# Local attention scored in pairs of heads over 64 rows, roots by Ln and Exp, the band zeroed by GpSimd after the exponential

## The chip, the cores and the metric

The kernel runs on the 8 cores of one Trainium2 chip. The metric is the time of one execution on the device in microseconds, that of the slowest core. Each core has its own engines: TensorE (PE in the profile, with PEld for its weight loads), VectorE (DVE), ScalarE (ACT), GpSimd (POOL) and SyncE (SP), which here issues the DMAs.

## The reference

The input x is (4, 1024, 256) in float32, four sequences of 1024 tokens. The operations, cut to what matters:

```
x = x + 0.5 * ffn(layernorm(x))     # two layers, weights l = 0, 1
x = x + attention(layernorm(x))     # causal, 16 heads of 16
x = x + 0.5 * ffn(layernorm(x))     # the same two layers again

layer l of ffn:
  q, k, v = split(shift(x) @ wqkv)             # 8 heads of 64
  q = q / max(norm(q), 1e-12) * q_scale ; k alike ; rotary with xpos
  s = (8 * q) . k      # query i sees keys j of its own and the previous
                       # window of 128, with i - 128 <= j <= i
  x = x + softmax(s) @ v @ wo
  h = shift(x); h = (h - mean) / sqrt(var + 1e-5) * ln_g + ln_b
  a, g = split(h @ w1 + b1)                    # 682 columns each
  x = x + (a * gelu(g)) @ w2 + b2
```

`shift` takes the second half of the columns from the token before. All is float32, and products must keep nearly that accuracy.

## The kernel before

**Work split.** Two cores share a sequence. Each computes on 8 tiles of 128 tokens and writes five of them, tiles 3 to 7. The tokens are ordered so that the tiles ahead of the written ones hold what local attention needs (EDGE is 3, and at tile 2 the band has a mask of its own, `band_edge_T`). There are four local passes, two layers before the global attention (8 tiles each) and two after (6, of which the first gives keys only, and 5). That makes 27 tile steps n, 26 of them full. The global attention goes over query tile pairs p = 1 to 3.

**Exact products.** A float32 operand is split into a high part, rounded to the float32r form that TensorE reads, and a low part, the rest. `product` (L883) adds three matmuls, hi by hi, hi by lo and lo by hi. The splits are made by ScalarE (a copy that rounds) and by VectorE or GpSimd (a subtraction).

**Stages and order.** Each engine runs a fixed list of stages, written out by hand in `ORDER`. A name like C.3.1 is stage C of tile step 3, part 1. Every engine runs its list strictly in order and waits on semaphores; `work` (4 banks), `st` (3 banks, `st_ps`) and `ov` (1 bank, `o_ps`) are the PSUM banks that pass between them.

**A tile step in local attention.** H transposes the shifted tile, A1 makes q, k and v, ScalarE copies them out (L1192, L1185), and rotary and scales follow on VectorE and GpSimd (L1710 to L1726). AN takes the inverse norms of 8 q heads and 8 k heads, on GpSimd: a floor (L1733) and a power of -0.5 (L1735). AM multiplies by them (L1746). A2 transposes q and k for four heads at a time, so that a head's 64 columns stand on rows. From there come, per half of the heads: `qA` (high part of q on rows 0 to 63, copied again to rows 64 to 127, L1201 and L1205), `kA` (high part of k above, low part below, L1201, L1467), and `qB` and `kB` (low part of q with negated maxima, and high part of k with a selector, L1465, L1753 and L1213). S makes rough scores from the high parts, one matmul a head over 128 rows of which q's second half meets k's low part (L939). VectorE takes the row maxima, M transposes them (L893), and ScalarE writes them negated into `qB` (L1213). C makes the exact scores, transposed, keys on rows: a matmul of the band mask with the identity (L963), kA by qA (L964), kB by qB (L965). The query tiles are the key tile's own and the next, 256 columns. ScalarE takes the exponential (L1228), PV sums with v (L979, L981).

**The rest of a step.** D1 and D2 project by wo (E: layer norm, whose reciprocal root `rstd` is a power on GpSimd, L1759). F takes hidden chunks of 128 columns; for chunk 5, the tail of 42, g and a are two products. ScalarE takes gelu (L1274), VectorE multiplies by a, G splits (L1285 on ScalarE, L1777 on GpSimd), and Z is the second product. In global attention U makes rough scores (L1053), CC exact ones (L1081) with the causal mask by identity matmuls (L1085), ScalarE the exponentials (L1372), PP the sums with v (L1101). Its products already go two heads at a time, each over 64 of the 128 rows. WS splits the weights of a pass as they land, high part on ScalarE, low part on VectorE.

## Time and profile before

| | before |
|---|---|
| time, median of 3 runs | 934.25 us |
| lowest, highest | 890.33, 961.26 us |
| profiled execution | 892.03 us |
| its span, slowest core | 890.2 us |
| spans of the 8 cores | 883.0 to 890.2 us |
| mean granted TensorE clock of the cores | 0.954 to 0.967 |
| DMA, over the span | 28.39 MB, 32 GB/s |

The profile shows one execution, on its slowest core. Its span is counted from the first to the last instruction, and its time has 1.8 us more. Busy times of engines overlap, so they don't add up to the span. Matmuls overlap with one another too: the time from one start to the next is shorter than the length of one. "Idle before" a group is the time that the engine had nothing running just ahead of it, with what ended the wait behind the arrow.

### The profile page before, as it was taken

To read this page: it belongs to the slowest core of one execution; us is meant where nothing else is said; L and a number is where in the kernel's file an instruction comes from. 1 tells how busy PE (TensorE), PEld (TensorE's weight loads), DVE (VectorE), ACT (ScalarE), POOL (GpSimd) and SP (SyncE) were. 2 spreads that over 40 slices of the span, in tenths; PEclk is the share of its full clock that TensorE was granted. 3 is DMA by queue.
4 is the path that set the end of the run, shared out by engine and by line. 5 is a ranking of instruction groups with operands and counts; after the bars stand their busy time and mean duration, and the time that the engine had idled before them with its cause. 6 is when DMAs were issued, how large, how long until landed. Compare 5 with 4: busy or idle time off the path is not lost. (4 is left out here: it accounts for less than half of the span.)

```text
span 890.2 us, 17916 instructions; the slowest of 8 cores (883.0 to 890.2 us)
## 1 busy us (share of the span) xinstructions
PE 785.8 (88%) x5884; PEld 649.2 (73%) x5884; DVE 584.4 (66%) x1431; ACT 568.0 (64%) x1045; POOL 476.9 (54%) x606
## 2 busy tenths in 40 slices
PE   1668999999998998997899989888889998889987
PEld 1446889889887988995675544444778987778987
DVE  7787786556569777357667868732886645687432
ACT  2546677776777777755364665778557965675752
POOL 5796566385668276649732600062585246963241
PEclk9878999999999999998899969999999999998998
DMA  6530000200102102001000000120200201101000
GB/s 170 132 67 7 12 14 7 66 17 15 38 20 57 46 10 57 5 4 40 0 19 1 2 7 2 54 63 2 81 13 10 64 13 42 34 3 35 8 13 24
DMA packets 46427, 28.39 MB, mean 32 GB/s; under 512 B 27787, under 2 KB 42242, under 8 KB 46338
## 3 DMA queue, kind: packets, MB, share of 16 engines
q1 hardware_dynamic: 46338, 27.24, 12.0%
q8 instruction: 51, 0.84, 0.4%
q14 instruction: 38, 0.31, 0.1%
HBM read 23.10 MB, written 0.66 MB: 27 GB/s over the span
## 5 line engine op out<-in xcount | busy, mean ns | idle before, releaser
L1777 POOL TENSOR_TENSOR actT_lo<-act,actT_hi 128x256 fp32r<-128x256 f32 (+3 forms) x84 | 59.6, 713 | 101.9 <-ACT actT_hi L1285 101.7
L1372 ACT ACTIVATE a_probs<-st_ps 128x512 f32<-128x512 f32 x144 | 78.4, 598 | 36.5 <-PE st_ps L1081 20.6
L885 PE MATMUL work_ps<-hnT_hi,w_hi 128*128 128x256 f32 (+3 forms) x336 | 96.3, 288 | 1.7 <-issue 1.1
L887 PE MATMUL work_ps<-hnT_hi,w_lo 128*128 128x256 f32 (+3 forms) x336 | 94.7, 283 | 0.0
L886 PE MATMUL work_ps<-hnT_lo,w_hi 128*128 128x256 f32 (+3 forms) x336 | 94.2, 281 | 0.0
L1726 POOL TENSOR_TENSOR by_cos<-by_cos,by_sin 128x512 f32<-128x512 f32 x53 | 69.3, 1309 | 45.0 <-DVE by_sin L1448 44.8
L1621 DVE TENSOR_REDUCE top_of_block<-work_ps 128x1 f32<-128x512 f32 (+3 forms) x128 | 68.2, 584 | 20.6 <-PE work_ps L1053 11.3
L1735 POOL TENSOR_TENSOR inv<-inv,minus_half 128x16 f32<-128x16 f32 (+1 forms) x27 | 78.4, 2905 | 2.2
L981 PE MATMUL o_ps<-v,probs 128*128 128x65 f32 x416 | 78.3, 277 | 0.7 <-ACT probs L1228 0.7
L964 PE MATMUL st_ps<-qA,kA 128*128 128x256 f32 (+1 forms) x216 | 76.8, 357 | 0.0
L885 PE MATMUL work_ps<-wqkv_hi,hT_hi 128*128 128x512 f32 x160 | 70.1, 438 | 7.5 <-DVE hT_lo L1430 5.8
L1481 DVE CUSTOM_DVE_ANT_0 work_ps<-work_ps,band 128x256 f32<-128x256 f32 (+1 forms) x176 | 68.3, 439 | 12.4 <-PE work_ps L939 11.5
L1526 DVE SCALAR_TENSOR_TENSOR act<-work_ps,b,act 128x256 f32<-128x256 f32 (+3 forms) x84 | 38.4, 461 | 55.1 <-PE work_ps L887 31.9
L979 PE MATMUL o_ps<-v,probs 128*128 128x65 f32 x368 | 70.9, 275 | 3.4 <-ACT probs L1228 1.7
L1228 ACT ACTIVATE probs<-st_ps 128x512 f32<-128x512 f32 (+1 forms) x108 | 57.8, 558 | 17.1 <-PE st_ps L965 14.7
L886 PE MATMUL work_ps<-wqkv_lo,hT_hi 128*128 128x512 f32 x160 | 65.8, 411 | 0.0
L887 PE MATMUL work_ps<-wqkv_hi,hT_lo 128*128 128x512 f32 x160 | 65.7, 410 | 0.0
L981 PEld LDWEIGHTS o_ps<-v,probs 128*128 128x128 f32 x416 | 62.7, 194 | 1.3 <-ACT probs L1228 0.9
L885 PEld LDWEIGHTS work_ps<-hnT_hi,w_hi 128*128 128x128 f32 (+1 forms) x336 | 60.7, 181 | 3.3 <-issue 1.5
L979 PEld LDWEIGHTS o_ps<-v,probs 128*128 128x128 f32 x368 | 56.8, 194 | 6.5 <-ACT probs L1228 3.7
L886 PEld LDWEIGHTS work_ps<-hnT_lo,w_hi 128*128 128x128 f32 (+1 forms) x336 | 60.5, 180 | 0.9
L965 PE MATMUL st_ps<-qB,kB 128*128 128x256 f32 (+1 forms) x216 | 60.9, 282 | 0.0
(204 smaller groups left out, 2447.7 us busy)
## 6 DMA issues: line engine op xcount, KB each, us to landing
staged<-in_L_ffn_wqkv SPq DMA_DIRECT2D x15, 384.0 KB
staged<-in_L_ffn_w SPq DMA_DIRECT2D x16, 341.0 KB
rot<-in_rope_local SPq DMA_DIRECT2D x27, 128.0 KB, 2.3
x_shift<-x_tok SPq DMA_DIRECT2D x53, 56.0 KB, 1.9
staged<-in_L_ffn_wo SPq DMA_DIRECT2D x8, 256.0 KB
staged<-in_L_ffn_w SPq DMA_DIRECT2D x4, 384.0 KB
res<-in_L_attn_x SPq DMA_DIRECT2D x8, 128.0 KB, 5.1
staged<-in_L_ffn_w SPq DMA_DIRECT2D x4, 256.0 KB
```

The lines of the kernel that those rows point to most:

```text
L885: eng.matmul(to, ahi, bhi, start=(k == 0), stop=False)
L886: eng.matmul(to, ahi, blo, start=False, stop=False)
L887: last = eng.matmul(to, alo, bhi, start=False, stop=(k == len(parts) - 1))
L964: eng.matmul(to, kA[:, h, n % RQ, :], ring_of(qA, h, own, n), start=False, stop=False)
L965: last = eng.matmul(to, kB[:, h, n % RQ, :], ring_of(qB, h, own, n), start=False, stop=True)
L979: eng.matmul(to[:, m, :], probs[:, (n - 1) % 2, h, P:2 * P], v1[:, (n - 1) % VR, h, :], start=True, stop=False)
L981: last = eng.matmul(to[:, m, :], probs[:, n % 2, h, 0:P], v1[:, n % VR, h, :], start=starts(n), stop=True)
L1372: eng.activation(a_probs[:, turn % 2, head, :], st.of(use)[:, :], ACT.Exp).then_inc(st.freed(use), 1)
L1481: last = eng.tensor_tensor_reduce(rough, rough, mask[:, keys], 1.0, MASKED, ALU.add, ALU.max, top[:, n % 2, h:h + 1])
L1621: eng.tensor_reduce(to, work.of(use)[:, 0:tiles * P], AX_X, ALU.max).then_inc(work.freed(use), 1)
L1726: eng.tensor_tensor(by_cos[:, g, :], by_cos[:, g, :], by_sin[:, g, :], ALU.add).then_inc(rope_sem, 1)
L1735: eng.tensor_tensor(inv[:, n % 2, mine, :], inv[:, n % 2, mine, :], minus_half[:, 0:2 * H].rearrange("p (g h) -> p g h", g=2)[:, mine, :], ...
```

## The change

**Heads in pairs.** `qA`, `qB`, `kA` and `kB` go. In their place stand `q_hi`, `q_lo`, `k_hi` and `k_lo`, in which two heads share the 128 rows, an even one above and an odd one below, and `neg_q`, the negated maxima of all heads on few rows. S and C run for a quad of four heads, two calls a tile in place of four. S takes one matmul a head over 64 rows, high part by high part (L958). C takes four a head over 64 rows (L1005): k_hi by q_hi, k_lo by q_hi, k_hi by q_lo, and a selector column, read 128 times, by `neg_q`. The two heads of a pair stand next to one another and write to two banks. One copy (L1297) and one subtraction make all the high and low parts of q, and one each those of k. GpSimd's copies to `kB` go.

**Mask.** Scores aren't masked by sum except at tile 2 (L983, one matmul of 512 columns a bank). Instead stage CZ on GpSimd zeroes, after the exponential, what lies outside the band, with `affine_select` (L1839): one for a pair of heads and a query tile. PV waits for it.

**Roots.** The powers on GpSimd go. ScalarE takes Ln and then Exp of -0.5 times it (L1199, L1201). For the norms GpSimd gives half of the negated sum of squares first (L1819), and puts one step of Newton behind it (stage NR, L1824 to L1830). ScalarE's tables are now loaded by hand, `use_table`, when the function needs another one.

**Other edits.** The weights' low parts go from VectorE to GpSimd but for four. The hidden tail is one product of 64 columns of g and 64 of a, which overlap the chunks beside them (`w2` has zeros there). In global attention the second diagonal key tile takes half the queries in CC and PP, and the causal mask is one matmul a bank. w1's second half comes in two DMAs a piece. And all lists of `ORDER` are new.

In the diff, one row of the new order stands for all of them.

```diff
-        "H.0~1 A1.0.2 A1.0.1 A1.1.2 A1.0.0 H.2 A1.2.2 A1.1.1 A1.1.0 H.3 A2.0.0~1 A1.3.2 S.0.1 S.0.0 S.0.2~3 A1.2.0 M.0 "
+        "H.0~1 A1.0.2 A1.0.0~1 H.2 A1.1.2 A1.2.2 A1.1.0 A2.0.0 A1.1.1 H.3 A2.0.1 A1.3.2 S.0.1 S.0.0 A1.2.0 A2.1.0 M.0 "
...
-                            last = eng.matmul(to, qA[:, h, n % RQ, :], keys, start=True, stop=True)
...
+                                last = eng.matmul(to, q_hi[half_rows(odd), i, n % RQ, :], keys, start=m == 0, stop=m == 1)
...
-                            eng.matmul(bank[:, m, 0:mine.stop], ident_bf[:, :], mask[:, 0:mine.stop], start=True, stop=False)
-                            eng.matmul(to, kA[:, h, n % RQ, :], ring_of(qA, h, own, n), start=False, stop=False)
-                            last = eng.matmul(to, kB[:, h, n % RQ, :], ring_of(qB, h, own, n), start=False, stop=True)
...
+                            for product_of in range(4):
+                                for odd in range(2):
+                                    rows = half_rows(odd)
+                                    to = banks[odd][:, m, mine].rearrange("p (t q) -> p t q", t=nq)
+                                    if product_of < 3:
+                                        keys = (k_hi, k_lo, k_hi)[product_of][rows, i, n % RQ, :]
+                                        moving = ring_of((q_hi, q_hi, q_lo)[product_of], rows, i, own, n)
+                                    else:
+                                        keys, moving = selector[rows, i:i + 1].to_broadcast([HD, P]), ring_of(neg_q, rows, None, own, n)
+                                    begun = m == 0 and product_of == 0 and not (with_mask and quad == 0)
+                                    ended = m == 1 and product_of == 3 and not (with_mask and quad == 1)
+                                    last = eng.matmul(to, keys, moving, start=begun, stop=ended)
...
+                                    if masked_by_sum(m):
+                                        eng.wait_ge(st.freed((m, hp)), st.turn((m, hp)))
+                                    else:
+                                        eng.wait_ge(zeroed_sem, zeroed.value((m, hp)))
...
+                        if m == HF:
+                            cols = slice(HID - TL, HID + TL)
+                            product(work.fill(eng, ("a", f, m))[:, 0:width], [(w1_hi[:, k, cols], w1_lo[:, k, cols], hnT_hi[:, k, 0:width],
...
-                                last[odd] = eng.matmul(banks[odd][:, m * PT:(m + 1) * PT], kT[rows, x, j * P:(j + 1) * P],
-                                                       qT_of(p)[rows, x, :], start=m == 0, stop=m == 1 and jp < p)
+                                last[odd] = eng.matmul(banks[odd][:, m * PT:m * PT + PT - q], kT[rows, x, j * P:(j + 1) * P],
+                                                       qT_of(p)[rows, x, q:PT], start=m == 0, stop=m == 1 and jp < p)
...
+                def use_table(name):
+                    if table[0] != name:
+                        eng.preload_act_table_set(name)
+                        table[0] = name
+
+                def inverse_root(to, x, **columns):
+
+                    use_table(EXP_SET)
+                    chain.step(eng.activation(to, x, ACT.Ln, **columns))
+                    chain.wait()
+                    return eng.activation(to, to, ACT.Exp, scale=-0.5)
+
...
+                        inverse_root(inv[:, n % 2, mine, :], half_ss[:, n % 2, mine, :], scale=-2.0).then_inc(first_root_sem, 1)
...
+                        inverse_root(rstd[:, r:r + 1], mv[:, r, 1:2], bias=eps[:, 0:1]).then_inc(root_sem, 1)
...
-                            eng.activation((qA, kA)[g][0:HD, heads, n % RQ, :], view[g * HD:(g + 1) * HD], ACT.Copy)\
-                               .then_inc(hi_sem, 1)
...
-                            eng.activation(qA[HD:P, heads, n % RQ, :], qA[0:HD, heads, n % RQ, :].bitcast(F32), ACT.Copy)\
...
+                        eng.activation(hi[:, :, n % RQ, :], split_view(use, HP), ACT.Copy).then_inc(hi_sem, 1)
...
-                        eng.activation(qB[HD:HD + H, :, n % RQ, :], work.of(use)[0:H, 0:P].rearrange("p (a q) -> p a q", a=1)
-                                       .to_broadcast([H, H, P]), ACT.Copy, scale=-1.0).then_inc(work.freed(use), 1)
...
+                        eng.activation(neg_q[0:HD + HP, n % RQ, :], work.of(use)[0:HD + HP, 0:P], ACT.Copy,
+                                       scale=-1.0).then_inc(work.freed(use), 1)
...
-                            eng.tensor_tensor(qB[0:HD, heads, r, :], view[0:HD], qA[0:HD, heads, r, :].bitcast(F32), ALU.subtract)
...
+                        eng.tensor_tensor(lo[:, :, n % RQ, :], split_view(use, HP), hi[:, :, n % RQ, :].bitcast(F32),
                                           ALU.subtract).then_inc(work.freed(use), 1)
...
+                    if stage == "WS":
+                        source, hi, lo = weights_in(n)
+                        eng.wait_ge(piece_hi_sem, piece_hi.value(n))
+                        eng.tensor_tensor(lo, source, hi.bitcast(F32), ALU.subtract).then_inc(piece_lo_sem["POOL"], 1)
...
-                        chain.step(eng.tensor_scalar(inv[:, n % 2, mine, :], ss[:, n % 2, mine, :], L2_FLOOR, None, ALU.max))
+                        eng.tensor_scalar(half_ss[:, n % 2, mine, :], ss[:, n % 2, mine, :], L2_FLOOR, -0.5, ALU.max, ALU.mult)\
+                           .then_inc(floor_sem, 1)
+                    if stage == "NR":
+                        mine = slice(normed(n)[0], 2)
+                        eng.wait_ge(first_root_sem, first_root.value(n))
+                        chain.step(eng.tensor_tensor(root_sq[:, mine, :], inv[:, n % 2, mine, :], inv[:, n % 2, mine, :], ALU.mult))
                         chain.wait()
-                        eng.tensor_tensor(inv[:, n % 2, mine, :], inv[:, n % 2, mine, :],
-                                          minus_half[:, 0:2 * H].rearrange("p (g h) -> p g h", g=2)[:, mine, :], ALU.pow).then_inc(inv_sem, 1)
...
+                    if stage == "CZ":
+                        hp = at[1]
+                        eng.wait_ge(st.freed((n, hp)), st.turn((n, hp)))
+                        h, h2 = heads_in(hp)
+                        for of_next in range(0 if full(n) else 1, 1 if ends(n) else 2):
+                            sign = -1 if of_next else 1
+                            part = probs[:, n % 2, h:h2 + 1:2, of_next * P:(of_next + 1) * P]
+                            last = eng.affine_select(out=part, in_=part, compare_op=ALU.is_ge, fill=0.0, base=0,
+                                                     pattern=[[0, 2], [sign, P]], channel_multiplier=-sign)
+                        last.then_inc(zeroed_sem, 1)
...
-                        eng.tensor_copy(kB[0:HD, heads, r, :], kA[0:HD, heads, r, :].bitcast(F32)).then_inc(copied_sem, 1)
```

On TensorE, at C of tile step 3 in the first pass, one head was a mask, kA by qA and kB by qB (x2 is a run of two alike):

```order
L963 MATMUL st_ps<-band_bf,ident_bf 128x256
L964 MATMUL st_ps<-qA,kA 128x256
L965 MATMUL st_ps<-qB,kB 128x256
L963 MATMUL st_ps<-band_bf,ident_bf 128x256
L964 MATMUL st_ps<-qA,kA 128x256
L965 MATMUL st_ps<-qB,kB 128x256
L939 MATMUL work_ps<-kA,qA 128x256 x2
L963 MATMUL st_ps<-band_bf,ident_bf 128x256
L964 MATMUL st_ps<-qA,kA 128x256
```

Now, at C.2.1, four heads are eight pairs (each row with x2 is one pair), here of tile 2, with its mask, ahead of S.4 for all eight heads and the sums of PV.2.1:

```order
L1005 MATMUL st_ps<-q_hi,k_hi 128x256 x2
L1005 MATMUL st_ps<-q_hi,k_lo 128x256 x2
L1005 MATMUL st_ps<-q_lo,k_hi 128x256 x2
L1005 MATMUL st_ps<-neg_q,selector 128x256 x2
L1005 MATMUL st_ps<-q_hi,k_hi 128x256 x2
L1005 MATMUL st_ps<-q_hi,k_lo 128x256 x2
L1005 MATMUL st_ps<-q_lo,k_hi 128x256 x2
L1005 MATMUL st_ps<-neg_q,selector 128x256 x2
L983 MATMUL st_ps<-band_edge_T,ident_bf 128x512 x2
```

The identity matmul ahead of each head is gone but for tile 2, and the pairs come in unbroken runs of eight and more.

On ScalarE, later in the first pass, a half of the heads took three copies, and the maxima 1024 columns:

```order
L1201 ACTIVATE qA<-work_ps 64x4x128
L1201 ACTIVATE kA<-work_ps 64x4x128
L1205 ACTIVATE qA<-qA 64x4x128
L1228 ACTIVATE probs<-st_ps 128x512 x4
L1274 ACT_TABLE_LOAD
L1274 ACTIVATE act<-work_ps,b 128x256
L1213 ACTIVATE qB<-work_ps 8x8x128
L1240 ACTIVATE oT_hi<-work_ps 128x512
L1285 ACTIVATE actT_hi<-act 128x256
L1274 ACTIVATE act<-work_ps,b 128x256
```

Now the table is changed for one gelu and back for the roots, each of two small activations, of the layer norm (`rstd`, 128x1) and of the next tile's norms (`inv`, 128x16):

```order
L1193 ACT_TABLE_LOAD
L1368 ACTIVATE act<-work_ps,b 128x256
L1193 ACT_TABLE_LOAD
L1199 ACTIVATE rstd<-mv,eps 128x1
L1201 ACTIVATE rstd<-rstd 128x1
L1199 ACTIVATE inv<-half_ss 128x16
L1201 ACTIVATE inv<-inv 128x16
L1332 ACTIVATE oT_hi<-work_ps 128x512
L1339 ACTIVATE hn<-x_tok,shift_by,rstd 128x128
L1339 ACTIVATE hn<-x_shift,shift_by,rstd 128x128
L1304 ACTIVATE neg_q<-work_ps 68x128
```

Two roots moved in from GpSimd, and the exponential's table stands ahead of them.

On GpSimd, a tile's norms were a floor and a power between additions of the rotary parts and the copies to `kB`:

```order
L1726 TENSOR_TENSOR by_cos<-by_cos,by_sin 128x512
L1733 TENSOR_SCALAR inv<-ss 128x16
L1735 TENSOR_TENSOR inv<-inv,minus_half 128x16
L1746 TENSOR_TENSOR qk<-by_cos,inv 128x8x64
L1753 CAST kB<-kA 64x4x128 x2
L1726 TENSOR_TENSOR by_cos<-by_cos,by_sin 128x512
L1746 TENSOR_TENSOR qk<-by_cos,inv 128x8x64
```

Now, in the first pass, a low part of the weights stands between the floor and the steps behind ScalarE's root, and eight selections, all of a tile step's, follow:

```order
L1819 TENSOR_SCALAR half_ss<-ss 128x16
L1784 TENSOR_TENSOR w_lo<-staged,w_hi 128x512
L1824 TENSOR_TENSOR root_sq<-inv 128x16
L1826 TENSOR_TENSOR root_sq<-root_sq,half_ss 128x16
L1828 TENSOR_SCALAR root_sq<-root_sq 128x16
L1830 TENSOR_TENSOR inv<-root_sq,inv 128x16
L1839 AFFINE_SELECT probs<-probs 128x2x128 x8
```

GpSimd's queue has the zeroing of one tile in a row with the norms of another.

## Rows read from the trace of the kernel before

**Rows 1.** The page: its heading and part 1, busy us of each engine.

```profile
span 890.2 us, 17916 instructions; the slowest of 8 cores (883.0 to 890.2 us)
PE 785.8 (88%) x5884; PEld 649.2 (73%) x5884; DVE 584.4 (66%) x1431; ACT 568.0 (64%) x1045; POOL 476.9 (54%) x606
```

**Rows 2.** Stretches from the span's start: busy us, instructions, TensorE clock, DMA.

```profile
0.00:45.00 45.00, 18.76 (x68) 13.86 (x69) 33.19 (x64) 18.69 (x30) 29.26 (x52) 0.92 0.58 149
45.00:400.00 355.00, 330.26 (x2435) 300.02 (x2436) 242.07 (x651) 245.76 (x444) 223.90 (x293) 0.97 0.12 28
460.00:640.00 180.00, 161.68 (x1401) 90.20 (x1400) 119.48 (x249) 117.76 (x221) 51.06 (x55) 0.95 0.08 22
```

**Rows 3.** TensorE's groups by shape: busy and mean ns; idle before, ended by.

```profile
...
L963 PE MATMUL st_ps<-band_bf,ident_bf 128*128 128x256 bf16 x160 | 45.6, 285 | 5.9 <-ACT qB L1213 4.1 <-ACT probs L1228 1.7
...
L939 PE MATMUL work_ps<-kA,qA 128*128 128x256 f32 x184 | 38.0, 314 | 11.2 <-DVE kA L1467 5.7 <-ACT qA L1205 3.1 <-ACT kA L1201 1.3
...
L885 PE MATMUL work_ps<-hnT_hi,w_hi 128*42 128x256 f32 x48 | 14.1, 293 | 0.0
...
```

**Rows 4.** TensorE in order of time, wide score heads: start us, us, operation.

```profile
152.56 0.27 PE L963 MATMUL st_ps<-band_bf,ident_bf 128*128 128x256 bf16 x1
...
152.91 0.28 PE L963 MATMUL st_ps<-band_bf,ident_bf 128*128 128x256 bf16 x1
...
153.27 0.28 PE L885 MATMUL work_ps<-wo_hi,oT_hi 128*128 128x256 f32 x1
153.39 0.28 PE L886 MATMUL work_ps<-wo_lo,oT_hi 128*128 128x256 f32 x1
```

**Rows 5.** The same, score heads with one query tile.

```profile
202.60 0.22 PE L963 MATMUL st_ps<-band_bf,ident_bf 128*128 128x128 bf16 x1
...
202.89 0.23 PE L963 MATMUL st_ps<-band_bf,ident_bf 128*128 128x128 bf16 x1
...
```

**Rows 6.** The same, 64-row pairs; the last row from a later-starting window.

```profile
469.17 0.50 PE L1081 MATMUL st_ps<-qT,kT 64*128 64x256 f32 x4
469.51 0.22 PE L1053 MATMUL work_ps<-kT,qT 64*128 64x128 f32 x2
...
469.39 0.28 PE L1081 MATMUL st_ps<-qT,kT 64*128 64x256 f32 x2
...
```

**Rows 7.** The same, global attention: scores, their mask, sums with v.

```profile
562.18 0.50 PE L1081 MATMUL st_ps<-qT,kT 64*128 64x256 f32 x4
562.61 0.50 PE L1085 MATMUL st_ps<-mask_T,ident_bf 128*128 128x128 bf16 x4
563.05 0.50 PE L1053 MATMUL work_ps<-kT,qT 64*128 64x512 f32 x2
...
563.70 1.92 PE L1101 MATMUL o_ps<-a_probs,a_v 128*17 128x256 f32 x32
...
```

**Rows 8.** ScalarE's groups by shape.

```profile
L1205 ACT ACTIVATE qA<-qA 64x512 fp32r<-64x512 f32 x52 | 32.8, 631 | 1.3
...
L1213 ACT ACTIVATE qB<-work_ps 8x1024 fp32r<-8x1024 f32 x26 | 26.4, 1014 | 10.8 <-PE work_ps L893 10.3
...
L1228 ACT ACTIVATE probs<-st_ps 128x512 f32<-128x512 f32 x88 | 50.7, 598 | 14.1 <-PE st_ps L965 11.8
...
L1274 ACT ACT_TABLE_LOAD x18 | 23.1, 1283 | 1.4 <-POOL actT_lo L1777 1.1
```

**Rows 9.** GpSimd's groups by shape.

```profile
L1735 POOL TENSOR_TENSOR inv<-inv,minus_half 128x16 f32<-128x16 f32 x26 | 76.8, 2953 | 2.2
...
L1733 POOL TENSOR_SCALAR inv<-ss 128x16 f32<-128x16 f32 x26 | 7.4, 284 | 4.6 <-DVE ss L1455 3.5
...
L1777 POOL TENSOR_TENSOR actT_lo<-act,actT_hi 128x256 fp32r<-128x256 f32 x60 | 45.0, 754 | 78.6 <-ACT actT_hi L1285 78.6
...
L1673 POOL TENSOR_SCALAR_AFFINE_SELECT band<-band 128x256 f32<-128x256 f32 x1 | 0.4, 398 | 0.1
```

**Rows 10.** VectorE's groups by shape.

```profile
L1467 DVE TENSOR_TENSOR kA<-work_ps,kA 64x512 fp32r<-64x512 f32 x54 | 37.4, 694 | 0.7
```

463 lines of the change are left out of this document (244 added, 219 removed), and 364 rows, old and new, of the table ORDER.

## Prediction

> **What bounds the kernel now.** I read the page first. TensorE is busy for 785.8 us of a span of 890.2 us, VectorE for 584.4, ScalarE for 568.0 and GpSimd for 476.9 [rows 1]. The table of stretches says where that holds: from 45 to 400 us, the first local passes, TensorE is busy for 330.26 of 355 us, and ScalarE, next in line of the others, for 245.76. Only the first 45 us are a start in which TensorE mostly waits (18.76 us busy), and there a granted clock of 0.92 stands beside it [rows 2]. So TensorE is the bound nearly everywhere: an instruction that leaves its queue is worth its pace, and one that leaves another engine is worth only the stalls that it ended. The profiled execution took 892.03 us, 1.8 us beyond its span, and lies within 0.2% of the lowest of the three times shown, while their median is 934.25. My sum is made against 892.0, and the forecast is to be read against that.
>
> The mean length of a matmul in the groups (0.28 to 0.37 us, [rows 3]) is not its price, since matmuls overlap. The price is the distance from one start to the next. In a product of whole rows it is 0.12 us for 256 columns (153.27 to 153.39 in [rows 4]). One head of local scores, mask, high part and low part together, takes 0.35 us, from 152.56 to 152.91 and on to 153.27 [rows 4], and with one query tile instead of two 0.29 us [rows 5]. Adding up mean lengths would overstate every saving here about threefold.
>
> **Local scores on TensorE.** The exact scores had 176 heads at 256 columns (the L963 rows are 160 of them with the plain band and 24 more, some narrow, with the edge band) and 40 at 128: 176 x 0.355 + 40 x 0.29 = 74.1 us. The rough scores had 184 wide and 24 narrow ones at 0.12: 25.0 us. Together 99.1 us. Now each exact head takes four products over 64 rows and no mask, and each rough one a single product, two heads at a time. The trace has such pairs in the attention stage. Two pairs start at 469.17 and 469.39, and the next pair at 469.51 [rows 6]. So a pair, two matmuls, costs 0.12 us once the array runs in halves, and the first pair after whole-row work 0.10 more. The way back is in 562.18 to 562.61: two pairs take 0.43 us, of which 0.24 is their own and 0.10 the way in, so 0.09 is the way out [rows 7]. New work: 54 calls x 8 pairs + 52 calls x 2 pairs = 536 pairs x 0.12 = 64.3 us. The written order puts these calls into 70 unbroken episodes: 70 x 0.19 = 13.3 us. The mask that remains for three tiles adds eight matmuls of 512 and four of 256 columns: 8 x 0.24 + 4 x 0.12 = 2.4 us. Sum 80.0 us, a saving of **19 us**. Bounds: an episode might cost as much as 0.29 us, when the wait before its first start is counted in (then 12 us are saved), and entering may be hidden where TensorE would have stalled anyway (then 28).
>
> What speaks against the change is this switching. The Trainium skill, "TensorEngine Tiling (Array Packing)", Key Properties, states that a change of tiling mode drains TensorE. By that rule, the trace agrees: the 0.10 and 0.09 us above are such drains; leaving them out would give 33 us saved in place of 19.
>
> **Other TensorE work.** The last hidden chunk of the feed-forward network was 42 rows of g and 42 of a, each a product of its own [rows 3]. Now 64 and 64 rows share one: 72 matmuls fewer of 256 columns and 12 of 128, 72 x 0.12 + 12 x 0.11 = 10.0 us. The causal mask of global attention takes two matmuls for a pair of heads where it took four: a call of 0.44 us (562.61 to 563.05, [rows 7]) becomes 0.24 plus some 0.05 of switching, 24 times: 3.7 us (from 2.5 to 4.8). A diagonal key tile needs only half its queries: 32 matmul records take 1.92 us, so one step of eight records 0.48, and half of that for 12 steps is 2.9 us [rows 7]. Four transposes fewer: 0.4 us. TensorE in all: 19.1 + 10.0 + 3.7 + 2.9 + 0.4 = **36 us**, from 27 to 47.
>
> **ScalarE.** Six copies of a tile's queries and keys at about 0.63 us [rows 8] become two of about that length: 158 became 53, so 105 x 0.62 = 65 us go. The negated maxima shrink from 1.014 us over 1024 columns [rows 8] to about 0.35 over 128, 26 x 0.66 = 17 us. Added are 152 small activations, the logarithms and exponentials of the roots. The trace has none so small. The two ScalarE rows give (1.014 - 0.631)/512 = 0.75 ns a column and an intercept of 0.25 us [rows 8]; below that lies nothing that the rows support, above it the whole 0.63. I take 0.27: 41 us. Table loads rise from 36 to 56 by the built order: 20 x 1.283 = 25.7 us [rows 8]. Narrower exponentials give back 5. The sum is 568 - 65 - 17 + 41 + 26 - 5 = 548 us. The Trainium skill, "ScalarE: Activation LUTs", Table sets: the hidden batching unit, counts about 2.7 us for a load; by that the 20 loads would be 54 us and the engine at 576. The trace has 1.283, and I use that. Either way ScalarE stays behind TensorE.
>
> **GpSimd and VectorE.** GpSimd loses 26 powers of 2.953 us (76.8) and much smaller work that I leave out, which makes the bound a safe one. It gets 176 affine selections over 256 columns. The only such rows are the ones that build the band, 0.398 us [rows 9]: 70 us. It gets three more small operations in each of 27 roots, at the 0.284 of the floor [rows 9], 23 us, and all but four of the weights' low parts. Its 256-column subtraction takes 0.754 [rows 9]; in proportion the 32,400 columns moved cost at most 95 us. So at most 477 - 77 + 70 + 23 + 95 = 588 us, under 70% of any span that I forecast. VectorE goes from 106 half-height subtractions of about 0.694 [rows 10] to 53 full ones, 37 us less, and loses the low parts too. Neither becomes the bound. Both copy work and powers were off TensorE's path, save where it stalled. Eight more DMA issues on SP (the second half of w1 comes in two parts) stand ahead of some shifts of x; at the start this is made good, since one rope table and the scales now come later than the first pieces of weights.
>
> **Stalls.** TensorE idles 11.2 us ahead of the rough scores, where it waits for kA and qA, and 5.9 ahead of the masks, mostly for qB [rows 3]. Three copies and two subtractions in a row become one of each, and qB's copy is a third as long. I take back half of this, 8 us, and 3 us at the start, where VectorE no longer splits the weights ahead of hT_lo. Against this stands a new step: the sums with v now wait until GpSimd has zeroed, two selections of 0.40 us a pair of heads, behind whatever is queued there, a subtraction of 0.75 us for instance [rows 9]. Queued behind the wait on TensorE's strict queue is all its other work. With 52 such calls and the other work that the order puts between score and sum, I take 0.13 us for each, 7 us (nothing to 40). Net 4 us less stall.
>
> **Sum.** 892 - 36 - 4 = **852 us**.
>
> **Rivals.**
> *The roots put ScalarE in the path (slower).* Before, a tile's root took 0.28 + 2.95 us on GpSimd [rows 9] with no other engine. Now it is floor on GpSimd, two activations on ScalarE (0.54), then four GpSimd steps (1.1), with 0.5 put on top for handing over: 2.4 us, already 0.8 less. But it stands in ScalarE's queue behind exponentials of 0.6 us [rows 8], and where a Gelu ran last it needs a load of 1.283 and another to go back. The normalised q and k wait for it, and so do the transposes. If the 53 roots of tiles and layer norms each held TensorE for 1.1 us, all of the gain, 58 us with what the stalls gave, would be gone; from there it is slower. With 1.6 us the time is 892 - 47 + 85 - 20 (roots that meet no load) = 910 us. For it: 20 more loads. Against it: ScalarE is free for over a third of the time, and the order interleaves other work. 0.08.
> *Pairs don't run together.* If accumulating into one bank twice running, or the selector read with one column repeated, kept the halves apart, each of the 1072 matmuls would cost 0.12: 64 us more, 916 us. The pair at 469.39 speaks against it [rows 6], though it never adds twice to one place. 0.03.
> *The zeroing and the table loads eat the gain.* With 0.6 us for each sum and 0.3 for each load switch, 25 to 35 us come back: 875 to 890 us. 0.17.
> *Stalls vanish.* If the lighter engines let TensorE be busy everywhere behind the start as it is from 45 to 400 us (93%), its 767 - 36 us there fill 786, and the time is 786 + 45 + 2 = 833 us; with the 47 us of the better bound it is 822. 0.17.
> *The forecast*, 838 to 872 us: 0.55.
>
> **How the numbers follow.** The forecast and its neighbour below lie under 874 us, which is 2% under 892, together with a small part of the third rival: faster 0.74. Within 2%, about what a measurement of this kernel can tell from no change, lies most of that rival and a little of the first: 0.17. Slower: 0.09. The range of 80% goes from 822, the vanishing stalls with the better bound of TensorE, to 888, the third rival's end.
>
> **What the new profile should show.** TensorE's own time near 750 us. Pairs of the new local score line starting 0.12 us after one another, with 0.2 at the first of each episode. Small activations near 0.27 us and selections near 0.40. ScalarE near 550 us with 56 loads of 1.28. No waits of half a microsecond or more for each sum with v behind the zeroing line. I would be wrong if a pair took 0.24 us, if TensorE waited mainly for GpSimd's q and k or its zeroed probabilities, or if the granted clock fell well below the present mean because the engine pauses more often.

## The result and the profile after

The changed kernel takes 862.36 us (median of four runs, 857.37 to 907.94). Its ratio to the kernel before is **0.9658**, with a 95% interval of [0.9616, 0.9699]. The medians of all runs (862.36 and 912.35) lie further apart, because some runs were disturbed; the ratio leaves these out. The profiled execution took 863.16 us beside 892.03, so 28.9 us went; the ratio stands for 30.5. The forecast was 852 us, 40 less, with 822 to 888 as the range.

The page of the changed kernel, its heading and the busy time of each engine, beside [rows 1]:

```profile
span 861.4 us, 18114 instructions; the slowest of 8 cores (848.7 to 861.4 us)
...
PE 757.1 (88%) x5976; PEld 623.7 (72%) x5976; DVE 490.2 (57%) x1318; ACT 529.0 (61%) x1112; POOL 445.2 (52%) x759
```

TensorE gave back 28.7 us, VectorE 94, ScalarE 39 and GpSimd 32. TensorE is still busy for 88% of the span. So the time fell by what left TensorE, and its pauses did not shrink.

The stretches, columns as in [rows 2]:

```profile
0.00:45.00 45.00, 22.00 (x91) 16.09 (x91) 25.67 (x68) 22.89 (x51) 27.46 (x57) 1.00 0.62 149
45.00:400.00 355.00, 328.63 (x2626) 294.02 (x2627) 204.81 (x603) 231.59 (x489) 227.79 (x397) 0.98 0.13 31
460.00:640.00 180.00, 158.46 (x1378) 97.69 (x1379) 110.40 (x252) 109.07 (x228) 53.61 (x82) 0.91 0.10 28
```

In the first 45 us TensorE now runs at full clock on this core, where it stood at 0.92. From 45 to 400 us it is as busy as before. From 460 to 640 us its clock is 0.91 where it was 0.95. These rows are of one core each, the slowest. Over all eight, the first 45 us went from 0.91 to 0.96 before to 1.00 on four cores and 0.96 on the other four, and the median from 460 to 640 us from 0.98 to 0.95. I come back to that.

TensorE's groups (busy and mean ns, idle before, ended by), beside [rows 3]:

```profile
L909 PE MATMUL work_ps<-ident,qk 128*128 128x128 f32 x212 | 31.5, 280 | 9.4 <-POOL qk L1851 4.5 <-ACT act L1368 1.9 <-ACT neg_q L1304 1.8
...
L958 PE MATMUL work_ps<-k_hi,q_hi 64*128 64x256 f32 x184 | 22.0, 320 | 6.9 <-DVE by_sin L1533 1.6 <-DVE act L1611 1.4 <-DVE oT_lo L1581 1.1
...
L1005 PE MATMUL st_ps<-q_hi,k_hi 64*128 64x256 f32 x176 | 29.8, 327 | 7.6 <-ACT probs L1320 5.5 <-ACT neg_q L1304 2.0
...
L1025 PE MATMUL o_ps<-v,probs 128*128 128x65 f32 x368 | 72.7, 280 | 5.0 <-POOL probs L1839 2.8 <-DVE o_tok L1575 1.7 <-issue 0.4
```

The waits ahead of the rough scores shrank from 11.2 to 6.9 us and are scattered over other releasers now. GpSimd's zeroing ends 2.8 us of pauses ahead of L1025, and 0.8 more ahead of L1027 (a second line of the same sums with v, not shown). One call of exact scores in order of time, beside [rows 4, 6]:

```profile
310.60 0.39 PE L1005 MATMUL st_ps<-q_hi,k_hi 64*128 64x256 f32 x2 [0.23 <-ACT probs L1320]
310.79 0.31 PE L1005 MATMUL st_ps<-q_hi,k_lo 64*128 64x256 f32 x2
310.91 0.31 PE L1005 MATMUL st_ps<-q_lo,k_hi 64*128 64x256 f32 x2
...
311.50 0.31 PE L1005 MATMUL st_ps<-neg_q,selector 64*128 64x256 f32 x2
311.79 0.36 PE L901 MATMUL work_ps<-wo_hi,oT_hi 128*128 128x256 f32 x1
```

The first pair is followed after 0.19 us and every later one after 0.12, as the attention stage had shown. The way out, from 311.50 to 311.79, is 0.29 us. So the way in costs 0.07 us above the pace and the way out 0.17. ScalarE's and GpSimd's new rows, beside [rows 8, 9]:

```profile
L1193 ACT ACT_TABLE_LOAD x56 | 71.8, 1283 | 18.9 <-PE work_ps L903 13.1 <-PE st_ps L1005 2.2 <-POOL half_ss L1819 1.8
...
L1304 ACT ACTIVATE neg_q<-work_ps 68x128 fp32r<-68x128 f32 x26 | 7.0, 269 | 8.8 <-PE work_ps L909 8.7
...
L1199 ACT ACTIVATE rstd<-mv,eps 128x1 f32<-128x1 f32 x26 | 7.6, 293 | 2.3 <-DVE mv L1600 2.2
...
L1201 ACT ACTIVATE rstd<-rstd 128x1 f32<-128x1 f32 x26 | 5.3, 203 | 0.8
```

```profile
L1839 POOL TENSOR_SCALAR_AFFINE_SELECT probs<-probs 128x256 f32<-128x256 f32 x176 | 66.8, 409 | 30.1 <-ACT probs L1320 29.4
...
L1828 POOL TENSOR_SCALAR root_sq<-root_sq 128x16 f32<-128x16 f32 x26 | 6.8, 261 | 2.3
```

A table load is 1.283 us as before, 56 of them. The small activations shown take 0.20 to 0.29 us, the selection 0.41, one operation of the Newton step 0.26.

For the account below I added up, over all matmuls of the trace, the distance from one start to the next (or the matmul's own length, where a pause follows it), stage by stage, and took the median of the 8 cores. Before, TensorE's work is 781.3 us and its pauses, counted from its first matmul on, are 83.6; after, 751.1 and 84.3.

| stage | before | after |
|---|---|---|
| local scores, rough and exact | 112.7 | 84.9 |
| plain products | 372.0 | 373.0 |
| local sums with v | 86.1 | 92.2 |
| transposes | 83.7 | 85.1 |
| global scores, rough and exact | 85.5 | 79.5 |
| global sums with v | 41.1 | 36.3 |

The distance to the next start books a way into the halves under the work ahead of the pairs. That explains only part of two rows that stand out: plain products did not fall though 84 matmuls left them, and the sums with v rose by 6 us with the same instructions. The other part is the clock.

The trace records when the granted clock was at its lower level. I took, of the time in which matmuls ran in such stretches, half, as an estimate of what they would have saved at full clock (medians of the 8 cores, with lowest and highest):

| slow clock in the work of | before | after |
|---|---|---|
| plain products | 18.0 | 21.3 |
| local sums with v | 0.0 | 3.6 |
| scores, local and global | 7.6 | 2.4 |
| all matmuls | 31.0 (26.4 to 36.3) | 33.2 (25.9 to 39.9) |

So 3.3 us of slow clock moved into the products and 3.6 us into the local sums, and some 5 us left the scores. As a whole it hardly changed.

### The profile page after: what moved, and what is told of

Same layout as the page of the kernel before. It is cut to its first block, busy times and chain, and to the rows that moved or that the text cites. A ratio compares the mean times of both kernels' runs of the same rounds, so it can differ in the third digit from the quotient of the medians.

```text
span 861.4 us, 18114 instructions; the slowest of 8 cores (848.7 to 861.4 us)
## 1 busy us (share of the span) xinstructions
PE 757.1 (88%) x5976; PEld 623.7 (72%) x5976; DVE 490.2 (57%) x1318; ACT 529.0 (61%) x1112; POOL 445.2 (52%) x759
## 4 chain that ended last, share of the span: by engine, by line
PE 54%; ACT 6%; DVE 5%; issue 4%; POOL 1%; DMA 1%; SPq 0%; ACTq 0%; POOLq 0%; DVEq 0%
PE work_ps L901 9%; PE work_ps L903 8%; PE work_ps L902 8%; PE work_ps L909 5%; PE st_ps L1005 4%; PE o_ps L1027 4%; PE o_ps L1154 4%; PE o_ps L1025 3%; PE st_ps L1132 3%; PE work_ps L1104 3%; DMA x_shift<-x_tok 1%; ACT a_probs L1469 1%; PE work_ps L1110 1%; DVE top_of_block L1708 1%; ACT L1193 1%
## 5 line engine op out<-in xcount | busy, mean ns | idle before, releaser
L1873 POOL TENSOR_TENSOR actT_lo<-act,actT_hi 128x256 fp32r<-128x256 f32 (+5 forms) x84 | 58.5, 706 | 72.5 <-ACT actT_hi L1380 71.7
L1469 ACT ACTIVATE a_probs<-st_ps 128x512 f32<-128x512 f32 (+1 forms) x144 | 73.1, 559 | 34.6 <-PE st_ps L1132 22.4
L901 PE MATMUL work_ps<-hnT_hi,w_hi 128*128 128x256 f32 (+3 forms) x308 | 90.2, 293 | 1.1 <-ACT act L1368 0.6
L903 PE MATMUL work_ps<-hnT_hi,w_lo 128*128 128x256 f32 (+3 forms) x308 | 86.9, 282 | 0.0
L902 PE MATMUL work_ps<-hnT_lo,w_hi 128*128 128x256 f32 (+3 forms) x308 | 86.5, 281 | 0.0
L1027 PE MATMUL o_ps<-v,probs 128*128 128x65 f32 x416 | 81.1, 286 | 1.6 <-DVE o_tok L1575 0.8
L1839 POOL TENSOR_SCALAR_AFFINE_SELECT probs<-probs 128x256 f32<-128x256 f32 x176 | 66.8, 409 | 30.1 <-ACT probs L1320 29.4
L1025 PE MATMUL o_ps<-v,probs 128*128 128x65 f32 x368 | 72.7, 280 | 5.0 <-POOL probs L1839 2.8
L1611 DVE SCALAR_TENSOR_TENSOR act<-work_ps,b,act 128x256 f32<-128x256 f32 (+4 forms) x84 | 37.8, 461 | 58.9 <-ACT act L1368 38.0
L1027 PEld LDWEIGHTS o_ps<-v,probs 128*128 128x128 f32 x416 | 65.1, 202 | 2.5 <-POOL probs L1839 1.3
L1025 PEld LDWEIGHTS o_ps<-v,probs 128*128 128x128 f32 x368 | 57.8, 196 | 8.9 <-POOL probs L1839 6.1
L1291 ACT ACTIVATE qk<-work_ps 128x512 f32<-128x512 f32 x53 | 31.6, 596 | 46.0 <-PE work_ps L903 45.6
```

The lines of the kernel that those rows point to most:

```text
L901: eng.matmul(to, ahi, bhi, start=(k == 0), stop=False)
L902: eng.matmul(to, ahi, blo, start=False, stop=False)
L903: last = eng.matmul(to, alo, bhi, start=False, stop=(k == len(parts) - 1))
L1025: eng.matmul(to[:, m, :], probs[:, (n - 1) % 2, h, P:2 * P], v1[:, (n - 1) % VR, h, :], start=True, stop=False)
L1027: last = eng.matmul(to[:, m, :], probs[:, n % 2, h, 0:P], v1[:, n % VR, h, :], start=starts(n), stop=True)
L1469: eng.activation(a_probs[:, turn % 2, head, cols], st.of(use)[:, cols], ACT.Exp).then_inc(st.freed(use), 1)
```

## The experiments

All are edits of the changed kernel, but for one of the kernel before. "Ratio" is to the kernel before, on the same chip. The changed kernel's own is 0.9658, and 0.001 of it is 0.9 us. "More" or "less" than the changed kernel is the difference of the ratios in these units, since the runs were on several chips. Each ratio's interval is 2 to 6 us wide to either side, so a difference of 2 or 3 us can't be told from none.

**The mask by TensorE again.**

```diff
-            return tile_of(n) == EDGE - 1
+            return True
...
-                        mask = band_edge_T
+                        mask = band_edge_T if tile_of(n) == EDGE - 1 else band_bf
...
-                    if stage == "CZ":
```

> The changed kernel, but the band is added by an identity matmul into both banks of every call of exact scores, as the changed kernel does at tile 2 alone, and GpSimd zeroes nothing. Theory (the gain comes from TensorE's instructions, and the zeroing costs only 3.6 us of pauses ahead of the sums, with some slow clock behind them): 48 more calls with two matmuls of 512 or 256 columns, 38 x 0.48 + 10 x 0.24 = 20.6 us added, 5 to 10 us given back, so 862 + 13 = 875 us (870 to 880). Rival (the sums with v wait so much for GpSimd that the zeroing eats what the mask gave): 862 us or less.

Measured: 869.75 us, ratio 0.9745 [0.9700, 0.9789], 7.8 us more than the changed kernel and just under the theory's range. The masks' row and that of the sums behind them (GpSimd ended no wait ahead of these any more):

```profile
L983 PE MATMUL st_ps<-band_bf,ident_bf 128*128 128x512 bf16 x80 | 24.1, 382 | 2.7 <-ACT probs L1320 1.8 <-ACT neg_q L1304 0.7
...
L1025 PE MATMUL o_ps<-v,probs 128*128 128x65 f32 x368 | 70.9, 274 | 2.1 <-DVE o_tok L1575 1.7 <-issue 0.4
```

In the account by stages exact scores rose by 20.6 us and pauses fell by 7.5. So the mask on TensorE has the size that I gave it, and the time rose by only 7.8 us of it. The other 13 are the zeroing's cost together with pauses that the masks now fill, so they bound the zeroing's cost from above.

**Neither mask nor zeroing.**

```diff
-                                    if masked_by_sum(m):
-                                        eng.wait_ge(st.freed((m, hp)), st.turn((m, hp)))
-                                    else:
-                                        eng.wait_ge(zeroed_sem, zeroed.value((m, hp)))
+                                    eng.wait_ge(st.freed((m, hp)), st.turn((m, hp)))
...
-                    if stage == "CZ":
```

> The changed kernel without the selections and without a mask in their place, save at tile 2: the local band is left out of the computation, so the outputs are of an unmasked softmax. It prices the zeroing as a whole. Theory: the pauses of 3.6 us ahead of the sums go and the clock's fall behind them with it, 4 to 10 us less, about 855 us. Rival 1 (other waits take their place at once): 860 to 864 us. Rival 2 (the zeroing is the bound of the local passes): under 845 us.

Measured: 856.53 us, ratio 0.9567 [0.9501, 0.9634], about 8 us less than with the zeroing, with intervals that still touch. Busy times:

```profile
PE 747.4 (88%) x5976; PEld 617.2 (73%) x5976; DVE 489.7 (58%) x1318; ACT 528.5 (62%) x1112; POOL 380.7 (45%) x583
```

GpSimd lost 64.5 us of work and the kernel some 8, so the zeroing is mostly, though not wholly, off the path. TensorE's pauses fell by some 4 us and the slow clock in its matmuls by 4.6, from 33.2 to 28.6. That is the theory's case.

**The halves one after the other.**

```diff
-                            for product_of in range(4):
-                                for odd in range(2):
+                            for odd in range(2):
+                                for product_of in range(4):
```

> The changed kernel with the two innermost loops of the exact scores exchanged: the four products of the even head first, then the four of the odd head, so that neighbours in TensorE's queue use the same 64 rows except at the seams. Same instructions, same results. Theory (two heads run side by side only when neighbours in the queue use different halves): 432 pairs lose 0.12 us each, less some 3 seams a call that still overlap: 33 to 52 us more, 895 to 914 us. Rival (the halves find each other whatever the order, or cost the same either way): 860 to 865 us.

Measured: 861.33 us, ratio 0.9641 [0.9607, 0.9676]. The theory fell: no change. One call, in order of time (x2 are two matmuls that start within a few ns):

```profile
312.68 0.40 PE L1005 MATMUL st_ps<-q_hi,k_hi 64*128 64x256 f32 x2
312.87 0.32 PE L1005 MATMUL st_ps<-q_hi,k_lo 64*128 64x256 f32 x2
...
313.11 0.33 PE L1005 MATMUL st_ps<-neg_q,selector 64*128 64x256 f32 x2
313.22 0.39 PE L1005 MATMUL st_ps<-q_hi,k_hi 64*128 64x256 f32 x2
...
313.46 0.28 PE L1005 MATMUL st_ps<-q_lo,k_hi 64*128 64x256 f32 x1
313.46 0.28 PE L1005 MATMUL st_ps<-q_hi,k_lo 64*128 64x256 f32 x1
313.57 0.28 PE L1005 MATMUL st_ps<-q_lo,k_hi 64*128 64x256 f32 x1
313.57 0.39 PE L1005 MATMUL st_ps<-neg_q,selector 64*128 64x256 f32 x2
```

Four products of the even head stand in the queue ahead of the odd head's first, and yet the odd head's first starts together with the even head's first, at 312.68. The trace does not say which half a matmul uses; I tell them apart by their order in the edit and by their operands. So read, the halves do run side by side, but neighbours in the queue need not use different halves: here each half went through its own list, and the single rows near the end are where the two lists were out of step.

**The hidden tail's product twice.**

```diff
-                            product(work.fill(eng, ("a", f, m))[:, 0:width], [...]).then_inc(work_ready, 1)
+                            bank = work.fill(eng, ("a", f, m))
+                            for _ in range(2):
+                                last = product(bank[:, 0:width], [...])
+                            last.then_inc(work_ready, 1)
```

> The changed kernel with the product of the hidden tail issued twice into the same bank (the second overwrites the first), which gives TensorE back as many matmuls of the feed-forward network as before the change. Theory (an instruction that leaves TensorE's queue is worth its pace): 72 x 0.12 + 12 x 0.11 = 10 us more, 872 us. Rival (TensorE's pauses swallow a good part of it, and the saving of the tail was never had): 862 to 866 us.

Measured: 872.25 us, ratio 0.9754 [0.9704, 0.9804], 8.6 us more. Plain products rose from 373.0 to 381.7 us in the account and pauses did not move. The tail's saving was had in full; what cancelled it in the table are the 3.3 us of slow clock and the ways into the halves that are booked there.

**Powers on GpSimd again.**

```diff
-                        inverse_root(inv[:, n % 2, mine, :], half_ss[:, n % 2, mine, :], scale=-2.0).then_inc(first_root_sem, 1)
...
-                        eng.wait_ge(first_root_sem, first_root.value(n))
-                        chain.step(eng.tensor_tensor(root_sq[:, mine, :], inv[:, n % 2, mine, :], inv[:, n % 2, mine, :], ALU.mult))
...
+                        eng.tensor_tensor(inv[:, n % 2, mine, :], half_ss[:, n % 2, mine, :],
+                                          minus_half[:, 0:2 * H].rearrange("p (g h) -> p g h", g=2)[:, mine, :], ALU.pow).then_inc(inv_sem, 1)
...
+                        chain.step(eng.tensor_tensor(rstd[:, r:r + 1], rstd[:, r:r + 1], minus_half[:, 0:1], ALU.pow))
```

> The changed kernel, but the inverse norms of local q and k and the reciprocal roots of the local layer norms are powers on GpSimd again, at the places of its queue where the Newton step and the shift stand; ScalarE's 104 small activations for them go, and with them the table loads that only they needed. Theory (the roots were off TensorE's path before and are off it now): 858 to 867 us. Rival 1 (the small activations and table loads in ScalarE's queue ate part of the gain): 850 us or less. Rival 2 (GpSimd, which now also zeroes the band, can't carry the powers of 2.95 us): 870 us or more.

Measured: 909.84 us, ratio 1.0175 [1.0136, 1.0214], **46 us more** and slower than before the change. The power itself, and TensorE's waits ahead of the transposes of q and k and of the sums with v:

```profile
L1815 POOL TENSOR_TENSOR inv<-half_ss,minus_half 128x16 f32<-128x16 f32 x26 | 76.3, 2936 | 0.4
```

```profile
L909 PE MATMUL work_ps<-ident,qk 128*128 128x128 f32 x212 | 35.9, 303 | 24.6 <-POOL qk L1836 23.6 <-ACT neg_q L1292 0.9
...
L1025 PE MATMUL o_ps<-v,probs 128*128 128x65 f32 x368 | 73.4, 282 | 8.2 <-POOL probs L1824 6.0 <-DVE o_tok L1563 1.7 <-issue 0.4
```

The waits for GpSimd's q and k went from 4.5 to 23.6 us, those for its zeroing ahead of L1025 from 2.8 to 6.0. ScalarE lost 37 us of work, with 42 table loads in place of 56, and nothing came of it. Of the 46 us some 31 are longer pauses of TensorE and some 15 slow clock in its matmuls (48.2 us in place of 33.2): a longer wait is paid for twice.

**Powers for q and k alone**, the layer norms' roots left with ScalarE. Of the edit above without its last line, the core:

```diff
+                        eng.tensor_tensor(inv[:, n % 2, mine, :], half_ss[:, n % 2, mine, :],
+                                          minus_half[:, 0:2 * H].rearrange("p (g h) -> p g h", g=2)[:, mine, :], ALU.pow).then_inc(inv_sem, 1)
```

> The changed kernel with only the inverse norms of q and k as powers on GpSimd; the roots of the layer norms stay with ScalarE. It splits the 48 us that both cost together. Theory (26 powers of 2.94 us over 16 columns ahead of q and k are the cost): 895 to 908 us. Rival (the layer norm's powers, with the shift behind them and ScalarE's input waiting, are half of it): 875 to 890 us.

Measured: 890.36 us, ratio 0.9980 [0.9953, 1.0008], 28.7 us more than the changed kernel. That lies between the two ranges. So of the 46 us some 29 are the norms of q and k and 17 the layer norms; each theory had a part.

```profile
L909 PE MATMUL work_ps<-ident,qk 128*128 128x128 f32 x212 | 36.5, 306 | 22.7 <-POOL qk L1842 21.7 <-ACT neg_q L1298 0.9
```

**Powers, with the mask by TensorE**, the edits of two runs above together:

```diff
+            return True
...
+                                          minus_half[:, 0:2 * H].rearrange("p (g h) -> p g h", g=2)[:, mine, :], ALU.pow).then_inc(inv_sem, 1)
...
+                        chain.step(eng.tensor_tensor(rstd[:, r:r + 1], rstd[:, r:r + 1], minus_half[:, 0:1], ALU.pow))
```

> The changed kernel with both the powers on GpSimd (as in the run with powers alone, 910 us) and the band by a mask on TensorE (as in the run with the mask alone, 870 us), so that GpSimd has the powers but no zeroing. Theory (the 48 us of the powers are GpSimd's queue, which can't hold powers and zeroing together): 872 to 882 us. Rival (a power of 2.95 us stands in the way of q and k by itself in the new order): 895 us or more.

Measured: 893.19 us, ratio 1.0014 [0.9990, 1.0037], just under the rival's 895 and far from the theory. Against the run with the mask alone the powers cost 24 us, against 46 with the zeroing. So half of their price is there without any zeroing, and the other half comes only when the zeroing shares GpSimd's queue with them. Seen the other way: with the powers, the zeroing makes the kernel 14 us slower than the mask on TensorE does (ratios 1.0175 and 1.0014); with ScalarE's roots it makes it 7.8 us faster. What the powers hold up is seen in the wait for q and k:

```profile
L909 PE MATMUL work_ps<-ident,qk 128*128 128x128 f32 x212 | 33.9, 292 | 17.8 <-POOL qk L1826 16.5 <-ACT neg_q L1292 0.9 <-DVE top L1551 0.4
```

**The whole diagonal tile.**

```diff
-            return P if jp == p and m == 1 else 0
+            return 0
```

> The changed kernel with all 256 query columns at the second diagonal key tile of the global attention, in scores, exponentials and sums with v. The mask stays as it is and so misses one block: causality is left out there. Theory (the half diagonal is worth its columns): 24 pairs x 0.06 and 96 sums of half the columns, some 4 to 5 us on TensorE, and 128 more columns in 48 exponentials where TensorE waits for these: 866 to 870 us. Rival (nothing of it is on the path): 861 to 864 us.

Measured: 863.92 us, ratio 0.9657 [0.9612, 0.9701], no change, as the rival had it. But the interval is 4 us to either side. In the account the global scores and sums rose by 2.9 us, the very size that the prediction gave them, and whether that reached the end this run can't tell. The page's busy times show 5 us more on ScalarE (534.0) and none on TensorE as a whole (755.1).

**A way out and in, in each call of exact scores.**

```diff
+                            if m == 1:
+                                eng.matmul(banks[0][:, 0, mine.start:mine.start + HD], ident_bf[:, :],
+                                           band_bf[:, P - 1:P].to_broadcast([P, HD]), start=False, stop=False)
```

> The changed kernel with one small matmul over all 128 rows (identity by a column of zeros, 64 times) put in the middle of each of the 54 calls of exact scores, which adds zero to a bank. Theory (each way into and out of the halves costs TensorE 0.10 + 0.09 us): 54 x (0.19 + 0.03 to 0.06 of its own) = 12 to 14 us more, 874 us. Rival (the way in and out hides behind weight loads or costs less in a busy queue): 864 to 867 us.

Measured: 871.04 us, ratio 0.9738 [0.9698, 0.9778], 7.1 us more. In order of time:

```profile
318.01 0.28 PE L1008 MATMUL st_ps<-neg_q,selector 64*128 64x256 f32 x2
318.22 0.20 PE L995 MATMUL st_ps<-band_bf,ident_bf 128*128 128x64 bf16 x1
318.35 0.39 PE L1008 MATMUL st_ps<-q_hi,k_hi 64*128 64x256 f32 x2
318.57 0.28 PE L1008 MATMUL st_ps<-q_hi,k_lo 64*128 64x256 f32 x2
```

From the last pair ahead (318.01) to the second behind (318.57) it is 0.56 us, where two paces of 0.12 would be 0.24. TensorE's work rose by 14.1 us, 0.26 for each of the 54, so the theory's price was right. Its pauses shrank by 4.5 us, and the time rose by less than the theory's 12 us and by more than its rival's 5.

**TensorE kept busy in its waits.** Ahead of 22 waits a helper takes the bank that is filled next and writes it with matmuls that nobody reads:

```diff
+                    if (stage, *at) in FILL:
+                        keep_busy(stage, at, FILL[(stage, *at)])
...
+                    for _ in range(times):
+                        eng.matmul(bank[:, 0:2 * P], ident_bf[:, :], band_bf[:, :], start=True, stop=True)
```

> The changed kernel with matmuls of no use (identity by band, bf16, 128 rows, 256 columns) put ahead of 22 waits of TensorE of 0.4 to 3.8 us that end with data and not with a bank, as many as fill each at 0.12 us, 168 in all, written to the bank that is filled anew behind the wait. Theory (TensorE's granted clock falls to half behind pauses, and some 8 to 10 us of the changed kernel's time are such slow stretches in its busy parts): a third to two thirds of the slow stretches go, 849 to 858 us. Rival 1 (the slow stretches have another cause): 862 us. Rival 2 (the filling delays the real work): 866 us or more.

Measured: **847.18 us**, ratio 0.9481 [0.9431, 0.9531], 15.8 us less than the changed kernel and more than the theory had asked for. What it removes is seen in the changed kernel at one wait of 1.76 us. TensorE in order of time, and then the stretches around it (columns as in [rows 2]):

```profile
765.21 0.36 PE L901 MATMUL work_ps<-wo_hi,oT_hi 128*128 128x256 f32 x1 [1.76 <-DVE oT_lo L1581]
765.40 0.28 PE L902 MATMUL work_ps<-wo_lo,oT_hi 128*128 128x256 f32 x1
...
766.34 0.41 PE L901 MATMUL work_ps<-wo_hi,oT_hi 128*128 128x256 f32 x1
766.55 0.41 PE L902 MATMUL work_ps<-wo_lo,oT_hi 128*128 128x256 f32 x1
```

```profile
763.00:765.00 2.00, 0.45 (x4) 0.21 (x2) 2.00 (x4) 0.92 (x3) 0.62 (x3) 1.00 0.00 0
765.00:767.00 2.00, 1.79 (x10) 1.82 (x11) 1.65 (x9) 0.00 (x0) 1.75 (x5) 0.64 0.00 0
767.00:769.00 2.00, 2.00 (x8) 1.71 (x8) 1.11 (x2) 0.00 (x0) 1.87 (x2) 0.51 0.00 0
769.00:771.00 2.00, 2.00 (x13) 1.68 (x12) 1.08 (x2) 1.15 (x3) 0.27 (x1) 1.00 0.12 33
```

Up to the wait the granted clock is 1.00. Behind it the same products of 256 columns start 0.21 us apart in place of 0.12: the granted clock is 0.64 and then 0.51, that is the lower of its two levels (1.2 GHz in place of 2.4), and full again in the stretch from 769 us. The wait cost its 1.76 us, and every product behind it some 0.09 more. The same place with the useless matmuls in the wait stays at full clock on the core shown (on two of the other cores the lower level still falls between 751 and 756 us):

```profile
750.00:752.00 2.00, 1.52 (x13) 1.04 (x11) 1.48 (x5) 0.29 (x2) 1.37 (x2) 1.00 0.00 0
752.00:754.00 2.00, 1.01 (x10) 0.92 (x11) 2.00 (x6) 0.89 (x3) 0.85 (x5) 1.00 0.00 0
754.00:756.00 2.00, 2.00 (x19) 1.93 (x17) 1.14 (x7) 0.00 (x0) 1.92 (x3) 1.00 0.00 0
```

Over the whole kernel the slow clock in TensorE's matmuls fell from 33.2 to 15.2 us (13.3 to 19.2), and that is the size of the gain. By die (first the changed kernel, then this one) and by stretch:

```profile
die 0 (median of its cores): 851.8 us, clock 0.962
die 1 (median of its cores): 854.4 us, clock 0.959
```

```profile
die 0 (median of its cores): 842.0 us, clock 0.979
die 1 (median of its cores): 843.1 us, clock 0.982
```

```profile
460.00:640.00 180.00, 161.04 (x1480) 100.13 (x1478) 117.59 (x268) 114.25 (x238) 57.97 (x91) 0.98 0.11 28
```

**The same in the kernel before**, ahead of 26 of its waits, among them:

```diff
+    ('E2', 26): 24,
...
+    ('A2', 22, 1): 17,
...
+                        eng.matmul(bank[:, 0:2 * P], ident_bf[:, :], band_bf[:, :], start=True, stop=True)
```

> The kernel before the change with the same useless matmuls ahead of 26 of its own waits of 0.4 to 3.3 us, 208 in all. Theory (the changed kernel lost 8 to 10 us more to slow stretches than the kernel before did): before gains less by this than the 15 us of the changed kernel, 5 to 8 us, ratio 0.991 to 0.994. Rival (both kernels lose the same to slow stretches, and the change gave none of its gain back there): 13 to 16 us less, ratio 0.982 to 0.985.

Measured: 881.58 us, ratio 0.9890 [0.9845, 0.9935], 9.8 us less. Between the theory and its rival. The kernel before gained 6 us less by it than the changed one, but with some 4 us of interval on either side of each ratio that is not clear of noise. Nor were the two filled alike: the slow clock in matmuls fell here from 31.0 to 19.3 us, by 12, and in the changed kernel by 18. So these runs don't show that the changed kernel had lost more to the clock.

**More of it in the changed kernel:**

```diff
+                        if n <= 3 and stage in ("A2", "A1", "S"):
+                            eng.matmul(bank[:, 0:P], ident[:, :], ident[:, :], start=True, stop=True)
+                        else:
+                            eng.matmul(bank[:, 0:2 * P], ident_bf[:, :], band_bf[:, :], start=True, stop=True)
```

> The changed kernel with the busy waits of the earlier run and 55 more useless matmuls, at what was left of its waits for data and at five waits in the first 60 us (these with the float32 identity, 128 columns). Theory: the slow stretches between 20 and 70 us and around 600 and 750 us shrink, 842 to 846 us. Rival (what is left of slow stretches hangs on waits for banks, which this doesn't fill): 847 us, no change.

Measured: 846.22 us, ratio 0.9492 [0.9452, 0.9533]. No further change, as the rival had it; whether its reason holds, waits for banks, was not tested. The mean clock still rose a little (0.979 and 0.982 on the two dies to 0.983 and 0.985).

## Why the forecast was right, and where it was short

The direction, the bound and the range held; of 40 us forecast some 30 came. TensorE's work fell by 30 us where 36 were forecast, and its pauses did not fall by 4. Without the slow clock in its matmuls the work fell by 33 us (750.1 to 717.2), so the largest term was nearly right, and what is missing is some 5 us of stalls, 3 of work and 2 of clock. By the prediction's own steps:

**Local scores on TensorE, 19 us.** The table has 27.8 us less. Off it come the ways in that are booked elsewhere, 0.07 to 0.10 for each of the 70 episodes, 5 to 7 us, and 3.5 us of slow clock that left these rows for others (4.4 to 0.9 us). That leaves 17 to 19 us: right in size. No run gives back the old scores, so this is read from the traces alone. Pairs start 0.12 us apart, as forecast; the way in and out is 0.24 us together in the call shown, where I had 0.19, and 0.26 with a small matmul of its own in the experiment. The Trainium skill, "TensorEngine Tiling (Array Packing)", Key Properties, has TensorE drained at a change of tiling mode; the trace agrees, and the price here is about 0.2 us a round. Without any such price the prediction's own terms give 32 us saved and not 33. The mean lengths in [rows 3] are 0.285 to 0.314 us, so they would have overstated a saving two and a half times rather than three.

**Tail, 10 us.** Right: giving it back cost 8.7 us on TensorE and 8.6 in time. **Causal mask and half diagonal, 6.6 us.** The global scores and sums fell by 10.8 us in the table, 9 without the slow clock. The half diagonal's 2.9 us was right on TensorE; its worth in time lies inside the interval of the run that gave it back and was not resolved. The mask's share was not tried by itself.

**Stalls, 4 us less.** Failed: pauses went from 83.6 to 84.3 us. The lighter copies did shorten the waits ahead of the rough scores, by 4.3 us. Against it stand the zeroing's 3.6 us and 1.7 us more ahead of the exact scores than there was ahead of the old masks (7.6 against 5.9).

**The clock: a term that my sum did not have.** A wait costs TensorE more than its own length, as the busy waits show. The term is large in both kernels, 31.0 us before and 33.2 after, and it comes back in part when waits are kept busy (15.2 us left, with the time 15.8 us lower; in the kernel before 19.3 us left, with 9.8 us less). But the change itself moved it by only 2 us, well inside the spread of the cores, so it is not what the forecast missed most. It changed places: out of the first 45 us and the scores, into products and local sums. I had named a fall of the mean clock as what would make me wrong. It did not fall (0.961 and 0.961 on the two dies before, 0.962 and 0.959 after).

**Zeroing.** I had 7 us for TensorE's waits, with nothing to 40 as bounds. Leaving it out gave about 8. The rows put only 3.6 us of pauses down to it; the other part is the clock behind these pauses (28.6 us of slow clock in matmuls without it, against 33.2). So the total was right in size, but it was not 7 us of waits.

**ScalarE** came out at 529.0 us where I had 548: with 0.20 to 0.29 us the small activations were near my 0.27, and the maxima took 0.269 us and not 0.35; the two make some 7 of the 19 us. 56 loads at 1.283 us was exact. The Trainium skill, "ScalarE: Activation LUTs", Table sets: the hidden batching unit, gives about 2.7 us for a load. This trace differs: a load took 1.283 us, and what stands behind it started within 0.02 us of its end. **GpSimd** took 445.2 us, well below my bound of 588 (which is 72% of the lowest time in my range, not under 70). The low parts took 64 us where I had 95, and what I had called much smaller work and left out was not small. The largest of it in the trace of the kernel before, the copies to `kB`:

```profile
L1753 POOL CAST kB<-kA 64x512 fp32r<-64x512 f32 x54 | 33.0, 618 | 23.0 <-ACT kA L1201 23.0
```

With the other powers, 64 us for the layer norms and global attention (L1826 alone 32.6), it made 97 us.

**Roots, costed at nothing.** "Powers were off TensorE's path" was true in the old order and is no statement about the new one. The rival had the roots as a danger with 910 us; the experiment reached 909.84 us by the opposite edit, with the powers left where they were. That the two numbers meet is chance. (By the rival's own sum the gain would be gone at 1.3 us a root, not at the 1.1 that it names.) The new order leaves no room for 2.95 us ahead of q and k, and none for a zeroing that queues behind it. So, in this order, the move of the roots is what makes the zeroing affordable. What the new order by itself is worth was not tried, and neither was the move of the weights' low parts to GpSimd.

## What to carry to other kernels

Price an instruction on the bounding engine by its distance to the next start, and a wait of TensorE by its length and the granted clock in the stretch behind it. Where a wait for data can't be removed, useless matmuls into the bank that is filled next may pay: here they gave 15.8 us, half as much as the whole change. Judge edits that shift work between engines as one set, since here one of them undone alone cost more than all had brought.
